# A two-layer transformer block: another order of the last batch element's tail, and its last tile's end on VectorE

### What is the reference?

```python
text_proj = text_feat @ Wt.T + bt                  # (B, L, H), H = 512
vision_proj = mean(vision_feat, 1) @ Wv.T + bv     # one row for each batch element
agreement = sum(text_proj * vision_proj, -1)
# three iterations; only the last one's gate is kept
w = softmax(2 * agreement, axis=1)                 # over the 1024 rows
wv = w * vision_proj
gate = sigmoid(text_proj @ Wg_t.T + wv @ Wg_v.T + bg)
fused = text_feat + gate * wv
out = (fused - mean) / sqrt(var + 1e-5) * gamma + beta
```

### What does the change do?

The positions of the tail's steps stand in a function of their own, `last7()`. The first gate product of chunk 7, `gm` of tile 0, is cut into four steps `gk` (three matmuls each) that stand between the steps of the softmax; the other three follow each other with the routed products `q2` between them. The positions of ScalarE's scalings `td` and sigmoids `sg`, of GpSimd's powers `tp` and additions `te`, and of the stores go by tile, 3.13 us apart. For tile 7 `td` and `te` are one operation on VectorE. In chunks 0 to 6 two pairs change places, so that turns and gate products stand in ascending order of the tile.

```diff
-FF_TURNED = ((1, -0.24, 0.12, 0.18), (1, -0.12, 0.25, 0.23), (2, 0.1, 0.36, 0.32), (2, -0.03, 0.55, 0.75))
-FF_GATE = ((2, -0.09, 0.32), (2, -0.11, -0.26), (3, -0.05, 0.86), (3, 0.38, 1.02))
+FF_TURNED = ((1, -0.24, 0.12, 0.18), (1, -0.12, 0.25, 0.23), (2, -0.03, 0.36, 0.32), (2, 0.1, 0.55, 0.75))
+FF_GATE = ((2, -0.11, -0.26), (2, -0.09, 0.32), (3, -0.05, 0.86), (3, 0.38, 1.02))
...
+def last7():
+
+    t = [(0.1, ("r1", 3)), (0.5, ("qT",)), (1.0, ("qm",)), (1.5, ("qb",)), (1.9, ("qn",)), (2.1, ("r4", 3)), (2.9, ("qs",)), (3.3, ("r6", 3))]
+    t += [(a, ("gk", k)) for k, a in enumerate((0.7, 1.6, 2.2, 3.2))]
+    t += [(a, ("gl", 7, i)) for i, a in enumerate((0.2, 1.1, 2.0, 5.0))]
+    t += [(a, ("gm", 7, i)) for i, a in enumerate((7.1, 11.6, 16.0), 1)]
+    t += [(3.6, ("q0", 0)), (4.3, ("q0", 1)), (3.9, ("q1", 3))]
+    t += [(a, ("q2", j)) for j, a in enumerate((4.7, 5.5, 6.3, 10.7, 15.2, 19.6), 2)]
+    t += [(a, ("dg", j)) for j, a in enumerate((4.0, 4.3, 5.8, 6.6, 8.0, 8.3), 2)]
+    t += [(a, ("sg", j)) for j, a in enumerate((4.6, 5.2, 6.2, 6.9, 7.6, 11.8, 16.3, 20.8))]
+    for j in range(8):
+        at = 5.7 + 3.13 * j
+        t += [(at + a, (s, j)) for a, s in ((0, "ta"), (0.75, "tb"), (1.45, "ts"), (2.4, "tc"), (2.5, "tp"), (3.8, "td"), (4.7, "te"), (6, "to"))]
+    return t
...
-    q = [(134.2, ("rl", 3)), (136.9, ("r1", 3)), (136.95, ("qT",)), (136.98, ("qm",)), (137, ("qb",)), (137.04, ("qn",)),
-         (137.06, ("r4", 3)), (137.1, ("qs",)), (137.12, ("r6", 3))]
+    q = [(134.2, ("rl", 3)), (136.4, ("q1", 2))]
     for i in range(4):
-        q += [(136.1 + 0.02 * i, ("gT", 7, i)), (136.3 + 0.02 * i, ("gh", 7, i)), ((136.97, 137.02, 137.08, 137.14)[i], ("gl", 7, i)),
-              ((137.3, 137.4, 137.5, 137.7)[i], ("gm", 7, i))]
-    for j in range(8):
-        s = 137.6 + 0.4 * j
-        if j < 2:
-            q += [(137.13 + 0.005 * j, ("q0", j))]
-        else:
-            q += [((137.15, 137.18, 137.5, 137.6, 137.8, 138)[j - 2], ("dg", j)), ((137.2, 137.35, 137.45, 137.55, 137.65, 137.8)[j - 2], ("q2", j))]
-        if j in (2, 3):
-            q.append(((136.4, 137.16)[j - 2], ("q1", j)))
-        q.append((137.25 + 0.2 * j, ("sg", j)))
-        q += [(s + a, (e, j)) for a, e in ((0, "ta"), (0.05, "tb"), (0.1, "ts"), (0.15, "tp"), (0.3, "tc"), (0.45, "td"), (0.55, "te"),
-                                           (0.65, "to"))]
+        q += [(136.1 + 0.02 * i, ("gT", 7, i)), (136.3 + 0.02 * i, ("gh", 7, i))]
+    q += [(136.9 + a / 5.4, s) for a, s in last7()]
...
+            elif s[0] == "gk":
+                k, use = s[1], ("gm", 7, 0)
+                if k == 0:
+                    free3(w, F.use[use])
+                w.wait_ge(s_gl, 29)
+                th, tl = split7(7, 0)
+                t = three(e, ring3(use), (th[:, k, :], tl[:, k, :]), (F.wh[:, k, :], F.wl[:, k, :]), k == 0, False)
+                if k == 3:
+                    w.wait_ge(d_gb4, 16)
+                    t = e.matmul(ring3(use), ident[:], F.gb[:], start=False, stop=False)
+                    t.then_inc(s_fill3.sem, 1)
...
-            elif s[0] == "te":
+            elif s[0] == "te" and s[1] < 7:
...
-            elif s[0] == "td":
+            elif s[0] == "td" and s[1] < 7:
...
+            elif s == ("te", 7):
+                bk, x, wt, sm = tile7(7)
+                w.wait_ge(s_t7, 48)
+                w.wait_ge(s_tp, 8)
+                e.scalar_tensor_tensor(x, bk, sm[:, 108:109], F.rows[:, 1, :], ALU.mult, ALU.add).then_inc(s_te.sem, 1)
```

More of the change, by code:

```diff
@@ L1625, in program @@
         for s in [s[1:] for s in O1 if s[0] == "3"] + O3:
-            if s[0] in ("cT", "gT", "gm"):
-                F.use[s] = len(F.use)
-                F.fill[s] = len(F.fill)
+            if s[0] in ("cT", "gT", "gm") or s == ("gk", 0):
+                use = s if s[0] != "gk" else ("gm", 7, 0)
+                F.use[use] = len(F.use)
+                F.fill[use] = len(F.fill)
             elif s[0] == "P" and s[3] % 2 == 0:
```

### What does the profiler show before the change?

One profiled execution on the slowest core, in us unless ns is written; L12 is line 12 of the kernel. 1 busy time (PEld: TensorE's weight loads), 2 busy tenths in 40 slices (PEclk: granted clock), 3 DMA queues, 4 the chain that ended last, 5 costly groups with the idle time before them and its releaser, 6 DMA issues. The chain is left out here.

```text
span 2252.3 us, 35504 instructions
## 1 busy us (share of the span) xinstructions
PE 2140.6 (95%) x12742; PEld 1638.3 (73%) x12742; DVE 1541.2 (68%) x3733; ACT 1002.0 (44%) x1874; POOL 923.3 (41%) x951
## 2 busy tenths in 40 slices
PE   7999999999999998889999997999999999999996
PEld 5666666666656664467777776888988888888884
DVE  5577776876686667456666678674576758676856
ACT  4155655655565556633443334452333334243323
POOL 1068776777777778653333334310110101010102
PEclk9999999999999998899999999999999999999998
DMA  7655545565565556211111231775566566656531
GB/s 234 78 82 98 98 77 90 98 100 82 87 117 79 82 82 147 72 52 59 59 57 56 66 113 66 264 296 183 189 220 215 197 213 224 226 190 227 184 137 41
DMA packets 115556, 295.00 MB, mean 131 GB/s; under 512 B 19358, under 2 KB 24478, under 8 KB 107184
## 3 DMA queue, kind: packets, MB, share of 16 engines
q1 hardware_dynamic: 115380, 292.74, 48.0%
HBM read 186.43 MB, written 54.81 MB: 107 GB/s over the span
## 5 line engine op out<-in xcount | busy, mean ns | idle before, releaser
L736 POOL TENSOR_TENSOR es<-es,er 128x512 f32<-128x512 f32 (+3 forms) x640 | 587.2, 953 | 255.0 <-PE psum L876 240.6
L977 ACT ACTIVATE er<-psum 128x512 f32<-128x512 f32 (+3 forms) x640 | 278.1, 471 | 285.9 <-DVE psum L1093 174.5
L1082 DVE CUSTOM_DVE_ANT_0 psum<-psum,mask_ts 128x384 f32<-128x384 f32 (+3 forms) x512 | 249.2, 502 | 151.8 <-PE psum L821 149.7
L821 PE MATMUL psum<-ks,qs 96*128 96x512 f32 (+3 forms) x768 | 259.2, 369 | 6.9 <-DVE mx L1082 3.2
L864 PE MATMUL psum<-qs,ks 100*128 100x512 f32 (+3 forms) x768 | 250.2, 362 | 10.3 <-DVE mx L1082 5.0
L55 PE MATMUL psum<-fah,fb 128*128 128x256 f32 x896 | 254.6, 284 | 0.8 <-ACT fr L2046 0.8
L57 PE MATMUL psum<-fah,fb 128*128 128x256 f32 x896 | 253.3, 283 | 0.0
L56 PE MATMUL psum<-fal,fb 128*128 128x256 f32 x896 | 253.2, 283 | 0.0
L2053 ACT ACTIVATE hh<-psum,cols 128x512 fp32r<-128x512 f32 x128 | 88.0, 688 | 333.7 <-DVE psum L2128 317.3
L821 PEld LDWEIGHTS psum<-ks,qs 96*128 96x128 f32 x768 | 138.8, 189 | 114.2 <-issue 30.2
L1086 DVE TENSOR_REDUCE mx<-psum 128x1 fp32r<-128x512 f32 x256 | 175.5, 686 | 60.3 <-PE psum L821 59.4
(11 more groups left out here) (277 smaller groups left out, 4929.0 us busy)
## 6 DMA issues: line engine op xcount, KB each, us to landing
fb<-w_d SPq DMA_DIRECT2D x56, 1792.0 KB, 7.9
qs<-stage SPq DMA_DIRECT2D x96, 256.0 KB, 5.7
ks<-stage SPq DMA_DIRECT2D x96, 256.0 KB, 8.2
w_d<-fb SPq DMA_DIRECT2D x8, 1792.0 KB, 6.8
rs<-rs_d SPq DMA_DIRECT2D x32, 256.0 KB
sa_d<-rs SPq DMA_DIRECT2D x32, 256.0 KB, 2.1
sx<-sa_d SPq DMA_DIRECT2D x8, 1024.0 KB, 5.8
xt<-in_x SPq DMA_DIRECT2D x32, 256.0 KB, 6.0
```

What stands on the lines that cost most here:

```text
L736: e.tensor_tensor(es, es, er, ALU.add).then_inc(s_add.sem, 1)
L821: t = e.matmul(bank1(*s)[:, v * wd:v * wd + wd], Q.qs[par][0:96, i, 128 * ti:128 * ti + 128], Q.ks[par][0:96, i, c0:c0 + wd], start=True, ...
L977: e.activation(dst, bank1("sc", g, c2, j, i)[:, off:512], ACT.Exp, scale=SCALE).then_inc(s_freeS.sem, 1)
L1082: t = e.tensor_tensor_reduce(out=ps, in0=ps, in1=mask_ts[:, 512 - wd:512], scale=1.0, scalar=-3e38, op0=ALU.add, op1=ALU.max, accum_out=mx ...
```

### How long did it take before?

| what | value |
|---|---|
| median of three runs | 2259.78 us |
| profiled execution, its own time | 2254.1 us |
| its span | 2252.3 us |
| TensorE busy in the span | 95% |
| granted clock 2100 to 2204 us / 2210 to 2217 us | 1.00 / 0.52 |
| TensorE busy 2217 to 2236 / 2236 to 2253 us | 18.53 us / 0.00 us |
| VectorE busy 2217 to 2236 / 2236 to 2253 us | 14.03 us / 8.38 us |
| TensorE waits for VectorE's `hl`, 1500 to 2204 us | 5.3 us in 5 waits, the longest 2.6 us |

### What did the forecast say?

The prediction took the last batch element's LayerNorm tail, with ScalarE and GpSimd handing tiles back and forth, as the bound. 6.1 us from the tail plus 0.5 from ring banks made 6.6 us less: 2253 us, range 2247.5 to 2258.5.

### Faster or slower?

About level: a run takes 0.31% less time than it did.

The changed kernel takes 2252.48 us (median of 8 runs, 2248.56 to 2256.11) against 2259.94 us for the kernel before in the same comparison: a ratio of 0.9969 with a 95% interval of 0.9958 to 0.998. By that ratio it is 7.0 us less (4.5 to 9.5); the two medians differ by 7.5. The profiled execution took 2256.11 us and is the slowest of the eight, while that of before (2254.1 us) was faster than all eight of its kernel in this comparison. The two spans, 2254.3 and 2252.3 us, must therefore not be subtracted: the changed kernel's trace is 5.4 us behind at the first turn of chunk 0, ahead of anything that the change touches.

The account below looks back on a forecast made before the run.

Parts of the forecast that it names:

- the side that had 0.51: Whole kernel: faster by over 0.3% had chance 0.51, within 0.3% 0.45, slower 0.04.
- Scalings stand behind sigmoids of later tiles and powers behind additions; set by tile, VectorE sets the pace: Last batch element's LayerNorm tail: queue order leaves VectorE idle 4.38 us; placing each at its tile's turn lets VectorE pace.
- GpSimd's 1.8 us per tile fit into VectorE's 3.20: LayerNorm tail: after reordering, GpSimd's 1.8 us per tile fit within the 3.20 us VectorE takes per tile.
- 26.5 us from the first multiplication to the last result: Tail: 24.9 us to the last centring's start, 0.8 until the last power, 0.75 for the new last operation.
- The pieces of the gate product between the softmax's steps delay the first multiplication by 1 to 3 us; 2.5 taken: Last element's softmax: nine matmuls hold back maximum and sum; first multiplication 1 to 3 us later, 2.5 taken, at 2217.2.
- The later products leave TensorE earlier, so no sigmoid is late: Tail: the gate products after the first leave TensorE earlier, so no sigmoid comes late; no separate size given.
- 0.5 us from ring banks that come free earlier in the earlier chunks: Earlier chunks: ascending turns and gates free ring banks slightly sooner; TensorE hardly waits there, so 0.5 us gained.
- The strongest way to the other side: Seven earlier chunk ends: reordering makes TensorE wait 2.6 us at each, 18 us in all, time 2271; no own chance.
- The profiled run of before, below the median, leans the time further down: Whole kernel: the earlier profiled run, 2254.1 us, lay below the median, leaning the measured time a little further down.
- In sum 6.6 us: Whole kernel: 6.1 us gained in the tail and 0.5 us in earlier chunks, giving about 2253 us.

### Why the prediction came out right, and which of its steps did not

The prediction was 2253 us with a range of 2247.5 to 2258.5; measured were 2252.48 us and a ratio of 0.9969. The gain (7.0 us, interval 4.5 to 9.5) is over 0.3% by a hair, on the side that had 0.51: which side it fell on was luck.

The main cause is the order in ScalarE's queue. The scaling of a tile (ScalarE's part in the end of its LayerNorm) stood behind sigmoids of later tiles that wait for TensorE. GpSimd's last addition to the tile waited for the scaling, the powers of later tiles (1/sqrt of the variance) stood behind that addition, and VectorE and the end of the kernel waited for those powers. With the order of scalings, powers and additions alone changed in the kernel before, the tail went from 40.7 to 33.1 us; with ScalarE's old order alone put back into the changed kernel it went from 34.5 to 38.5.

| kernel | first multiplication | last result | ratio to before |
|---|---|---|---|
| before | 5.6 us | 40.7 us | 1 |
| before, scalings and powers by tile | 5.3 | 33.1 | 0.9961 |
| before, that and the last tile's end on VectorE | 5.2 | 31.9 | 0.9955 |
| changed | 8.0 | 34.5 | 0.9969 |
| changed, ScalarE's and GpSimd's orders of before | 8.0 | 37.2 | 0.9976 |
| changed, ScalarE's order of before alone | 8.0 | 38.5 | 0.9991 |
| changed, first gate product in one piece | 5.5 | 35.8 | 0.9969 |
| changed, earlier chunks as before | 7.9 | 34.4 | 0.9968 |

Both middle columns count from the first step of the softmax of the last batch element, in one trace of each kernel. The first multiplication is VectorE's product of tile 0's gate with the routed row, the first of its six steps on each tile. The ratios' intervals are 0.2 to 0.3% wide, so the smaller differences between changed kernels rest on the traces.

- **Scalings stand behind sigmoids of later tiles and powers behind additions; set by tile, VectorE sets the pace.** Right for the scalings, and shown in both directions: the order took 7.6 us out of the tail of the kernel before, and ScalarE's old order put 4.0 us back, with VectorE idle again for powers (1.80 and 2.35 us). Before the change VectorE was idle for them for 4.5 us, after it never. For the powers it is not shown that they had to move. They stand behind additions in the new order too, all but one as before, and beside ScalarE's old order GpSimd's new one made the tail 1.4 us longer. It does not cover the whole gain either: with both old orders put back the changed kernel's tail was still 3.5 us shorter than before, 2.3 of them from a last sigmoid that starts at 24.2 us instead of 26.4, and 1.2 from the last tile's end on VectorE.
- **GpSimd's 1.8 us per tile fit into VectorE's 3.20.** They do, but 1.8 is only its own busy time. Power, scaling and addition wait for each other in turn, and that took 2.63 us a tile. The slack was 0.57 us a tile, where the prediction's figures give 1.4.
- **26.5 us from the first multiplication to the last result.** Measured 26.5 (2225.34 to 2251.82). Seven tiles at the pace of the old trace, 0.82 us from the start of the last centring to the operation behind it, and 0.75 for that operation.
- **The pieces of the gate product between the softmax's steps delay the first multiplication by 1 to 3 us; 2.5 taken.** Measured 2.4. The range was nine matmuls at 0.23 or at 0.43 us, less 0.8 us in which TensorE was idle anyway. 2.5 was picked from within it, and its closeness is luck. TensorE's timeline of the changed kernel:

```profile
2218.43 0.50 PE L55 MATMUL psum<-wh,th 128*128 128x512 f32 x1 [0.22 <-DVE tl L2202]
2218.77 0.40 PE L56 MATMUL psum<-wl,th 128*128 128x512 f32 x1
2219.00 0.45 PE L57 MATMUL psum<-wh,tl 128*128 128x512 f32 x1
2219.38 0.58 PE L1999 MATMUL psum<-qrow,one 1*128 1x1 f32 x2
2219.89 0.80 PE L55 MATMUL psum<-wh,th 128*128 128x512 f32 x1
...
2222.61 0.29 PE L2003 MATMUL psum<-sm,one 128*128 128x1 f32 x2
```

The first three took 0.95 us up to the broadcast of the maximum (2219.38), the six ahead of the softmax's sum 2.72 us (2219.89 to 2222.61), and TensorE's idle time that they filled was 0.41 and 0.77 us. The sum came 2.6 us later than before.

- **The later products leave TensorE earlier, so no sigmoid is late.** True, with the last one over at 24.7 us and wanted at 30.4. What the prediction did not see is that this lead was not needed. With the product in its old place and the scalings placed to fit, the tail takes 31.9 us and VectorE still waits for no sigmoid. The split is thus a loss of 2.6 us by these traces, unless ScalarE's order is left as the change has it: with the product in one piece and the changed order the tail is 1.4 us longer, as the first scaling then stands behind a sigmoid that comes late.
- **0.5 us from ring banks that come free earlier in the earlier chunks.** This step failed. With those chunks set back the ratio was 0.9968 instead of 0.9969, TensorE's waits for ring banks were 1.2 us instead of 1.7 (1.3 in the kernel before), and the distance from chunk 0 to chunk 1 was 98.73 us in all three kernels. In eight traces the time from the first turn to the last lies between 698.0 and 701.9 us, 698.0 to 700.5 in the order of before and 698.1 to 701.9 in the new one. The strongest way to the other side, 18 us of waits there, did not come either: TensorE waited 8.4 us in that stretch instead of 6.6.
- **The profiled run of before, below the median, leans the time further down.** It did not: over eight runs the kernel before has 2259.94 us, as over the first three (2259.78).
- **In sum 6.6 us.** The sum was close, but its parts were 6.2 us from the tail by the traces, where 6.1 were forecast, and nothing from the earlier chunks. The ratio says 7.0, with an interval 5 us wide; that it differs from 6.2 is not shown.

The Trainium skill, "GPSIMD Engine Reference", Engine selection, advises VectorE for an elementwise operation on a tile, with GpSimd about 2 times slower where there are two inputs. The traces agree roughly: 1.26 us for GpSimd's addition of 128x512 and 0.70 for VectorE's, 1.8 times. Moving the last tile's scaling and addition into one operation on VectorE took 1.2 us off the end: ScalarE's 0.69 us and GpSimd's 1.26 in a row became 0.75.

### What carries over to other kernels?

Where engines take steps in a fixed order, look in each queue for a short step whose data are ready standing behind one that waits for a slow producer. Here two scalings of 0.69 us in the wrong place cost 4 us. Such an order fits only the arrival times it was made for: after a producer is moved, place the consumers again. Measure each part alone, and also with the other parts in place: the split product is worth a loss of 2.6 us or a gain of 1.4 here, by the order it stands beside. When you ask whether a chain keeps pace, count its steps in turn (2.63 us) and not one engine's busy time (1.8 us). At the very end of a kernel, an operation moved to an engine that is about to be free can save a handover, here 1.2 us.

### What did the runs show of the hardware?

TensorE's clock outlived a first pause. In the changed kernel TensorE idled 1.78 us before the softmax's first transposition at 2217.83, and the next three matmuls still ran at the full clock. The drop came behind them, with TensorE busy at 1.25 of the 1.50 us up to 2219.3 and without a pause from there. Busy times by stretch of the changed kernel (the stretch; its length; busy us and instructions of TensorE, its weight loads, VectorE, ScalarE, GpSimd; then granted clock, DMA share, GB/s):

```profile
2217.80:2219.30 1.50, 1.25 (x5) 0.57 (x5) 1.36 (x3) 0.00 (x0) 0.00 (x0) 0.97 0.00 0
2219.30:2222.60 3.30, 3.30 (x9) 2.67 (x9) 0.76 (x2) 1.88 (x4) 0.00 (x0) 0.50 0.00 0
2222.60:2230.00 7.40, 7.40 (x26) 4.46 (x25) 6.82 (x13) 5.35 (x12) 0.69 (x2) 1.00 0.01 2
```

So work put into such a gap may run at 1.2 GHz, which is the 0.50 here. In the kernel before, which left the gaps open, the granted clock was 0.50 to 0.52 from 2210.4 to 2217.2, 6.8 us, and 1.00 behind that; in the changed kernel it was low for 3.3 us. Filled gaps thus cost 2.4 us up to the first multiplication and gave a full clock sooner, at 5.3 us after `r1` instead of 8.1. The Trainium skill, "TensorE: Matmul & The Clock Gate", Wait — 56ns, not 53.3ns?, gives 0.427 us from start to start of matmuls of 512 columns at the low clock and 0.216 at the high one. The traces agree at the low one (0.43) and show 0.23 at the high one, so the measured 0.23 counts here.
